# Inverse product behind the first v block, new buffer order, late final products, and the v factor on GpSimd

## The edit

The three inverse products stand behind v0 instead of one behind each v block. The tile buffers come in the order (2, 4, 0), and the two waits that guard them change places. The final products f2 and f3 stand behind the last tile on TensorE and VectorE, and f1 one tile later. Two of the four low patch blocks (w) stand behind q3 and q4. The product with v is taken by GpSimd right behind its normalization, and GpSimd scales the band ahead of the residual.

```diff
--- before.py
+++ after.py
@@ -891,7 +891,7 @@
         n_pool = sem("normed")
         w_pool = sem("norm_weighted")
         b_pool = sem("norm_biased")
-        y_dve = sem("v_multiplied")
+        y_pool = sem("v_multiplied")
         t_mm = sem("pixels_transposed")
         x_act = sem("channels_copied")
         fin_mm = sem("final_products")
@@ -914,12 +914,12 @@
             eng.wait_ge(fin_dve, count + FIN0)
 
         BLOCKS = [f"s{m}" for m in range(NS1)] + [f"q{q}" for q in range(NQK)] + [f"v{r}" for r in range(NV)]
-        PLAN = {"s2": ["t0"], "s4": ["t1"], "s6": ["t2"], "s8": ["t3"], "s10": ["f0"], "s11": ["f1"], "s13": ["f2"],
-                "s15": ["f3"], "v0": ["o0"], "v1": ["o1"], "v2": ["o2"]}
+        PLAN = {"s2": ["t0"], "s4": ["t1"], "s6": ["t2"], "s8": ["t3"], "s10": ["f0"], "s12": ["f1"],
+                "s15": ["f2", "f3"], "v0": ["o0", "o1", "o2"]}
         PLAN_ACT = {"s0": ["c0"], "s2": ["x0"], "s3": ["c1"], "s4": ["x1"], "s5": ["r0"], "s6": ["x2"], "s7": ["r1"],
                     "s8": ["x3"], "q0": ["w0"], "q2": ["w1"], "q3": ["w2"], "q4": ["w3"]}
-        PLAN_DVE = {"s3": ["e0"], "s5": ["e1"], "s11": ["f0"], "s12": ["f1"], "s14": ["f2"],
-                    "q0": ["f3"], "q1": ["y0"], "q2": ["y1"], "v0": ["w0", "w1", "w2", "w3"], "v1": ["a0"],
+        PLAN_DVE = {"s3": ["e0"], "s5": ["e1"], "s11": ["f0"], "s13": ["f1"],
+                    "s15": ["f2", "f3"], "q3": ["w0"], "q4": ["w1"], "v0": ["w2", "w3"], "v1": ["a0"],
                     "v2": ["b0", "a1", "b1"]}
 
         def rows_of_batch(eng, b, row):
@@ -970,7 +970,7 @@
 
         def s1_slot(m):
 
-            return (2, 0, 4)[m % 3]
+            return (2, 4, 0)[m % 3]
 
         def rows_of_image(tensor, b, j, h):
 
@@ -994,7 +994,7 @@
                 nc.gpsimd.memset(raw[0:NF + 1, :, 0:1], 0.0).then_inc(m_set, 1)
                 nc.gpsimd.memset(raw[LO:LO + NF + 1, :, HWID + 1:HWID + 2], 0.0).then_inc(m_set, 1)
                 pool.wait_ge(m_set, NSET)
-                for s in (xa_done, band_z, n_pool, w_pool, b_pool):
+                for s in (xa_done, band_z, n_pool, w_pool, b_pool, y_pool):
                     pool.sem_inc(s, 1)
 
                 def scale_band(k):
@@ -1023,6 +1023,16 @@
                         after(pool, w_pool, NCH * k + c + 1)
                         pool.sem_inc(pool_passed, 1)
                         nc.gpsimd.tensor_tensor(chunk, chunk, across(ln_b), ALU.add).then_inc(b_pool, 1)
+                        after(pool, b_pool, NCH * k + c + 1)
+                        pool.sem_inc(pool_passed, 1)
+                        after(pool, t_mm, NFIN * k)
+                        pool.sem_inc(pool_passed, 1)
+                        pool.wait_ge(v_act, 3 * (k + 1) + 2)
+                        pool.sem_inc(pool_passed, 1)
+                        nc.gpsimd.tensor_tensor(y[:, c * 8:(c + 1) * 8, :].rearrange("p m n -> p (m n)"),
+                                                d[:, c, :, :].rearrange("p i c -> p (i c)"),
+                                                vpix[:, c * CHP:(c + 1) * CHP, :].rearrange("p i c -> p (i c)"),
+                                                ALU.mult).then_inc(y_pool, 1)
 
                 def scale_residual(k):
                     after(pool, xr_in, 32 * (k + 1))
@@ -1038,8 +1048,8 @@
                         scale_band(k0 + j)
                     with pool.Fori(1, NPR - 2) as j:
                         normalize(k0 + j - 1)
+                        scale_band(k0 + j + 2)
                         scale_residual(k0 + j - 1)
-                        scale_band(k0 + j + 2)
                     for j in range(NPR - 2, NPR + 1):
                         normalize(k0 + j - 1)
                         scale_residual(k0 + j - 1)
@@ -1129,9 +1139,9 @@
                 def s1(k, m):
 
                     if m == 1:
+                        after(pe, d_dve, NCH * k)
+                    elif m == 2:
                         pe.wait_ge(v_act, 3 * k + 2)
-                    elif m == 2:
-                        after(pe, d_dve, NCH * k)
                     elif m >= 3:
                         after(pe, s1_dve, 16 * k + m - 2)
                     after(pe, wins_lo, NWP * k + m // (NS1 // 2) * 2 + 2)
@@ -1195,7 +1205,7 @@
                         after_final_sums(pe, NFIN * k)
                     else:
                         after(pe, x_act, NFIN * k + f)
-                    after(pe, y_dve, NCH * k + f // 2 + 1)
+                    after(pe, y_pool, NCH * k + f // 2 + 1)
                     for i in range(4):
                         to = banks[0:2 * NF, BT, :].rearrange("p (r s m x) -> p s r m x", r=PS, s=2, m=4)[:, :, :, i, :]
                         last = nc.tensor.transpose(to, y[:, 4 * f + i, :], K["identity"][:, :]
@@ -1282,7 +1292,7 @@
 
                 def copy_v(k, r):
                     after(act, v_mm, 3 * k + r + 1)
-                    after(act, y_dve, NCH * k)
+                    after(act, y_pool, NCH * k)
                     for s in range(2):
                         last = nc.scalar.activation(by_patch(vpix[PX * s:PX * (s + 1), :, r * VB:(r + 1) * VB]),
                                                     from_bank(banks[0:PX, r % 2 * 2:r % 2 * 2 + 2, :]
@@ -1325,7 +1335,7 @@
             @block.vector
             def _(dve):
                 v = nc.vector
-                for s in (wins_lo, s1_dve, qk_dve, u_dve, d_dve, var_dve, y_dve):
+                for s in (wins_lo, s1_dve, qk_dve, u_dve, d_dve, var_dve):
                     dve.sem_inc(s, 1)
                 dve.sem_inc(fin_dve, FIN0)
 
@@ -1339,21 +1349,13 @@
 
                 def centre(k, c):
                     after(dve, u_dve, NCH * k + c + 1)
+                    after(dve, y_pool, NCH * k)
                     v.scalar_tensor_tensor(d[:, c, :, :], u_sum[:, c, :].unsqueeze(2).to_broadcast([128, CHP, NF]),
                                            -1.0 / NF, pixels(c), ALU.mult, ALU.add).then_inc(d_dve, 1)
 
                 def variance(k, c):
                     after(dve, sq_act, NCH * k + c + 1)
                     v.tensor_reduce(var[:, c, :], sq[:, c, :, :], AX, ALU.add).then_inc(var_dve, 1)
-
-                def times_v(k, c):
-                    after(dve, b_pool, NCH * k + c + 1)
-                    after(dve, t_mm, NFIN * k)
-                    dve.wait_ge(v_act, 3 * (k + 1) + 2)
-                    halves = y[:, c * 8:(c + 1) * 8, :].rearrange("p m n -> p (m n)")
-                    v.tensor_tensor(halves, d[:, c, :, :].rearrange("p i c -> p (i c)"),
-                                    vpix[:, c * CHP:(c + 1) * CHP, :].rearrange("p i c -> p (i c)"), ALU.mult
-                                    ).then_inc(y_dve, 1)
 
                 def final(k, f):
                     if f == 0:
@@ -1380,7 +1382,7 @@
 
                 def row(*which):
                     run_row(PLAN_DVE, {"s": hidden_lo, "q": spectral_product, "v": lambda k, r: None},
-                            {"a": channel_sums, "b": centre, "e": variance, "y": times_v, "f": final,
+                            {"a": channel_sums, "b": centre, "e": variance, "f": final,
                              "w": window_lo}, *which)
 
                 dve.wait_ge(m_set, NSET)
```

## The program it belongs to

```python
def fsas(x, hid_w, hid_b, dw_w, dw_b, ln_w, ln_b, out_w, out_b):
    hidden = conv1x1(x, hid_w, hid_b)
    dw = conv3x3_depthwise(hidden, dw_w) + dw_b
    q, k, v = jnp.split(dw, 3, axis=1)
    qf = jnp.fft.rfft2(patch(q))
    kf = jnp.fft.rfft2(patch(k))
    out = jnp.fft.irfft2(qf * kf, s=(PS, PS))
    ...
    out = channel_layernorm(out, ln_w, ln_b)
    return conv1x1(v * out, out_w, out_b)
...
x2 = fsas(x2, ...)
return conv1x1(jnp.concatenate([x1, x2], axis=1), last_w, last_b)
...
x = x + _L1_conv_ref(_gn(x), ...)
```

## Baseline

| | |
|---|---|
| median of 3 runs | 13,051.52 us |
| profiled execution | 13,064.68 us, span 13,062.8 us, mean granted clock 0.953 |
| busy share | TensorE 77%, VectorE 74%, ScalarE 52%, GpSimd 42% |
| chain that ended last | PE 33%, DVE 18%, issue 10%, ACT 5%, POOL 3% |
| low part of a tile, VectorE, L1369 | 4,096 x 753 ns |
| high part of a tile, ScalarE, L1274 | 4,096 x 649 ns |
| spectra and v, TensorE, L1152 | 3 x 36,864 matmuls, 195 ns each, pipelined |
| final product, TensorE, L1212 | 2,048 x 651 ns |
| GpSimd band scaling, L1006 | 2,560 x 940 ns |

### One profiled run, no edit

One profiled execution on the slowest core, in us unless ns is written; L12 is line 12 of the kernel. 1 busy time (PEld: TensorE's weight loads), 2 busy tenths in 40 slices (PEclk: granted clock), 3 DMA queues, 4 the chain that ended last, 5 costly groups with the idle time before them and its releaser, 6 DMA issues.

```text
span 13062.8 us, 447980 instructions
## 1 busy us (share of the span) xinstructions
PE 10027.7 (77%) x177420; PEld 7017.5 (54%) x177420; DVE 9675.9 (74%) x16014; ACT 6776.4 (52%) x11762; POOL 5515.0 (42%) x4371
## 2 busy tenths in 40 slices
PE   2107777777588888887888888788888878888888
PEld 2104444434366666665666666566666656666665
DVE  7875555555478888886888888688888867888887
ACT  1002222222266666665666666566666656666665
POOL 0000000000155666654555556465656645555665
PEclk9998888888799999998999999899999989999999
DMA  7851111111155555544555555455555545555554
GB/s 298 319 218 54 54 53 53 54 53 53 47 86 92 92 92 94 94 87 83 92 92 94 93 92 92 73 92 92 92 92 94 93 80 88 91 96 94 92 92 87
DMA packets 1552065, 1267.58 MB, mean 97 GB/s; under 512 B 41437, under 2 KB 1467864, under 8 KB 1535448
## 3 DMA queue, kind: packets, MB, share of 16 engines
q1 hardware_dynamic: 1551748, 1264.51, 45.8%
q10 hardware_dynamic: 200, 1.29, 0.0%
HBM read 930.10 MB, written 335.54 MB: 97 GB/s over the span
## 4 chain that ended last, share of the span: by engine, by line
PE 33%; DVE 18%; issue 10%; ACT 5%; POOL 3%; DMA 2%; SPq 1%; DVEq 1%; ACTq 0%; POOLq 0%
PE banks L1152 18%; DVE hidden_lo L1369 5%; PE banks L1187 5%; PE banks L1212 4%; PE banks L1144 4%; ACT hidden_hi L1274 4%; DVE ot L1364 3%; DVE prod L1376 3%; DVE var L1347 2%; DVE u_sum L1338 2%; DVE d L1342 2%; POOL band L1006 2%; DMA xa<-in_x_dram 2%; ACT kspec L1280 1%; PE banks L1201 1%
## 5 line engine op out<-in xcount | busy, mean ns | idle before, releaser
L1152 PE MATMUL banks<-hidden_lo,G_hi 101*128 101x64 f16 x36864 | 3551.8, 195 | 592.7 <-DVE hidden_lo L1369 352.6
L1152 PEld LDWEIGHTS banks<-hidden_lo,G_hi 101*128 101x128 f16 x36864 | 3356.8, 103 | 1070.4 <-DVE hidden_lo L1369 559.6
L1152 PE MATMUL banks<-hidden_hi,G_lo 101*128 101x64 f16 x36864 | 3537.6, 195 | 14.9 <-issue 14.9
L1152 PE MATMUL banks<-hidden_hi,G_hi 101*128 101x64 f16 x36864 | 3536.2, 195 | 0.0
L1152 PEld LDWEIGHTS banks<-hidden_hi,G_hi 101*128 101x128 f16 x36864 | 3363.9, 103 | 163.9 <-issue 163.9
L1152 PEld LDWEIGHTS banks<-hidden_hi,G_lo 101*128 101x128 f16 x36864 | 3363.4, 103 | 2.5 <-issue 2.5
L1369 DVE SCALAR_TENSOR_TENSOR hidden_lo<-banks,hidden_hi 100x576 f16<-100x576 f32 x4096 | 3020.3, 753 | 391.6 <-ACT hidden_hi L1274 380.2
L1274 ACT ACTIVATE hidden_hi<-banks 100x576 f16<-100x576 f32 x4096 | 2577.5, 649 | 775.5 <-PE banks L1144 770.8
L1006 POOL TENSOR_SCALAR band<-raw,in_a_cur 113x258 f32<-113x258 f32 x2560 | 2347.1, 940 | 241.5 <-DMA raw<-in_x_dram 123.7
L1144 PE MATMUL banks<-hid_cur_hi,wins_lo 49*128 49x144 f16 x16384 | 1726.7, 229 | 641.3 <-DVE d L1342 278.0
L1030 POOL TENSOR_SCALAR xa<-xa,a_cur,c_cur 128x2048 f32<-128x2048 f32 x256 | 525.1, 2051 | 3551.4 <-DMA xa<-in_x_dram 3551.4
(11 more groups left out here) (202 smaller groups left out, 17889.4 us busy)
## 6 DMA issues: line engine op xcount, KB each, us to landing
xs<-in_x_dram SPq DMA_DIRECT2D x128, 2048.0 KB, 7.4
xa<-in_x_dram SPq DMA_DIRECT2D x512, 512.0 KB, 9.2
out_dram<-ot SPq DMA_DIRECT2D x512, 512.0 KB, 6.1
raw<-in_x_dram SPq DMA_DIRECT2D x496, 481.9 KB, 7.2
mixed<-local_scratch SPq DMA_DIRECT2D x512, 128.0 KB, 8.5
local_scratch<-y SPq DMA_DIRECT2D x192, 204.0 KB
xl<-in_x_dram SPq DMA_DIRECT2D x128, 216.0 KB
local_scratch<-y SPq DMA_DIRECT2D x128, 206.0 KB
```

Source lines behind the costliest of these rows:

```text
L1152: last = nc.tensor.matmul(to, G[g][:, ch, columns], hidden[h][:, o, :], start=n == 0, stop=n == 2)
```

## A guess before measuring

The prediction took the row as a ring of handovers in which no single engine sets the time. It netted its gains and losses at 0.4 us per row, times 256 about 100 us: 12,950 us, range 12,810 to 13,060 us.

## Timing with the edit

The kernel now needs 2.4% less time.

The changed kernel takes 12,738.4 us (median of 4 runs, 12,731.51 to 12,741.69) against 13,051.78 us; the ratio is 0.9759 with a 95% interval of 0.9742 to 0.9776.

What follows compares the result with a forecast made beforehand.

Steps and rivals of the forecast that it cites:

- The sign: Whole kernel: the change makes it faster, chance 0.74, against 0.13 for within 0.2% and 0.13 for slower.
- the inverse's move: Row's end: sums and centring run under the last two v blocks, gaining 1.29 us, mostly cancelled by 0.4 us on ScalarE.
- the 1.9 us it frees on VectorE lie beside TensorE-bound spectra: Spectra: moving two multiplications to GpSimd frees 1.9 us on VectorE, beside work that TensorE bounds; off the path.
- the sum: Whole row: the terms were taken to net 0.4 us gained per row, times 256 rows about 100 us.
- The late final products: Before the spectra: two final products fill TensorE's 2.19 us wait and a 0.68 us sum leaves; about 0.9 us gained.
- 1.29 us gained at the centring: Row's end: TensorE's wait per row for the channel sums and centring before tile buffers are refilled goes.
- 0.4 us lost on ScalarE: Tile phase: the third v copy, later by about 0.95 us, delays the first high part; ScalarE starts about 0.4 us later.
- The low patch blocks between the spectra: Spectra: low patch blocks placed between the spectral products cost perhaps 0.1 us per row.
- The opposite case that was named: ScalarE's delayed copy and late patch blocks cost 0.6 us more per row; row 0.2 us longer, about 13,100 us; slower 0.13.

## Looking back

### Why the prediction was wrong

The sign was right and the size was not: the prediction forecast 0.4 us per row and about 12,950 us with a range down to 12,810 us. The row became 1.42 us shorter and the time 12,738.4 us (ratio 0.9759).

**The main cause.** Two parts of the change make the gain, each shown alone. Moving the final products behind the last tile, and nothing else, took the kernel from 13,066.84 to 12,655.24 us (-412 us): 1.15 us per row between the ninth and sixteenth low part, and 0.54 us in the spectra. Scaling the band ahead of the residual on GpSimd, and nothing else, took it to 12,890.64 us (-176 us), all of it in the spectra. The two gains overlap, since both shorten the same multiplication by v on VectorE, which GpSimd's late work held up, and the inverse's move takes some 120 us back.

**That "the 1.9 us it frees on VectorE lie beside TensorE-bound spectra"** was the step that failed most. The 1.9 us are the two multiplications by v of a row, which the change moves to GpSimd. The step put the gain in the spectra at nothing, and they gave 0.69 us per row. The spectra were not bound by TensorE alone: the multiplication by v on VectorE stood in their way. In the kernel before, the second took 0.95 us, but in 205 of 256 rows the first took more than 1.0 us, up to 2.61 us, mostly held until GpSimd's last addition ended, and the spectral product behind it kept TensorE waiting. In 18 cases within 5,000 us of the trace the second multiplication instead waited for that addition, which makes its data. For this the stretch from the first spectra to the first inverse product varied from 10.95 to 12.16 us (10th to 90th percentile). After the change it is 10.97 us. What cured it was not the move to GpSimd: with the multiplication put back on VectorE the changed kernel took 12,723.93 us. GpSimd's earlier finish is enough. The Trainium skill has the rule on its page "SBUF — State Buffer", section "Who interferes with whom": a VectorE instruction with two SBUF inputs contends with a GpSimd instruction that reads SBUF. By that rule the multiplication of two SBUF tiles is exposed, and the trace agrees: 2.54 us, with its end 0.82 us behind GpSimd's addition.

**The band scaling's new place** had no term in the sum at all. GpSimd had waited 1,878.9 us within 5,000 us of the trace for the residual's DMA, with the band and the normalization standing behind. GpSimd had only 3% of the chain that ended last; the wait's effect was on where the normalization fell in the row.

**The late final products** were put at 0.9 us per row and gave 1.13 us in the whole change, 1.15 us alone. The mechanism was right: a sum of 0.68 us no longer stands ahead of the last low part, and two products run in TensorE's wait ahead of the spectra, which fell from 2.19 to 0.98 us per row. The term was sized somewhat too small, and a second effect was missed: the earlier last sum also brings forward the residual's load, and with it GpSimd's work.

**The inverse's move, and a sum that does not follow from its terms.** The terms that were named are 1.29 us gained at the centring, 0.4 us lost on ScalarE, 0.9 us gained at the last low part and 0.1 us lost to the patch blocks: 1.69 us together, and not 0.4 us. A loss of 0.4 us cannot cancel most of 1.29 us. The forecast of 0.4 us comes out only with the 1.29 us left at nothing, that is with the move as a loss of 0.4 us. The move did lose 0.41 us in the mean row, but that the sum had its size is luck: 0.17 us of it is a dip of TensorE's clock that the prediction did not have.

What the move did in most rows had the right players and too small a cost. The wait for the centring went (the centring ends 0.12 us after the first tile starts, 2.07 us before), but the first high part starts 1.32 us after the first tile and not 0.59 us, behind ScalarE's third v copy: 0.73 us later, where the prediction had 0.4 us. The first low part starts no earlier (2.00 against 1.99 us), and the next eight take 0.29 us more in the median row, because ScalarE's square and second high part are no longer hidden under the centring; with the rows in which the clock dips it is 0.44 us in the mean. With the inverse products, the buffer order and the two waits put back, the changed kernel took 12,628.69 us, 0.92% of the time before less.

**The low patch blocks between the spectra** were put at 0.1 us. With them, and with the multiplication by v on VectorE, the stretch to the first inverse product is 10.97 us; without them, with the band scaled early, it is 10.95 us: next to nothing.

The opposite case that was named, ScalarE's copy and the patch blocks costing 0.6 us per row more than assumed, did not come: the move cost what the sum had in effect taken, and the patch blocks nearly nothing.

### What to carry to other kernels

Look at the spread of an instruction's duration, not at its mean: one that takes 0.95 us in some rows and up to 2.6 us in others is being held, and the engine beside it tells by what. When a wait is taken off one engine, ask which engine did useful work under it; here ScalarE used the centring's time, and removing the wait made the row longer. Put a step that waits for a DMA behind those that do not, even on an engine that is off the path, when its work shares something with a critical one. Add up the terms of a forecast once more before it is used: here they did not give the sum.

### What the runs showed of the hardware that was not expected

VectorE's multiplication of two SBUF tiles showed as a longer instruction (up to 2.61 us instead of 0.95 us), not as a wait, when GpSimd's addition was running; VectorE's low parts (one input in PSUM) kept about 0.75 us beside GpSimd's work: one near 6,403.71 us in the kernel before took 0.75 us while a GpSimd multiplication ran from 6,403.55 to 6,405.38 us.

In the changed kernel TensorE's granted clock fell to half, 1.2 GHz, in two short stretches of 3.4 and 6.8 us about every 276 us, so that it stood at 0.97 to 0.98 over 300 us; in the kernel with the inverse products spread it was 1.00 over the same stretches, at about the same busy time of TensorE (269.69 and 269.66 us of 300). Just ahead of two of the falls, from 6,479.70 to 6,483.10 us and from 6,513.90 to 6,517.30 us, TensorE was busy for 2.05 and 1.95 us of 3.40, in the first tiles of a row. In eight rows, six or so then take 34.4 us and two 34.6 and 35.6 us. These regular dips stand in the traces of both kernels that have the inverse's move; why that order of the work brings them was not tried and stays open.
